# Tridiagonalization of a 1024 x 1024 matrix: order of a step, who stores w, and which sums share a product of ones

**Profile.** The page is one execution under the profiler, slowest core; times in us unless marked ns, Lnnn a source line. Parts: engine busy times, 40 slices in busy tenths (PEclk is TensorE's granted clock), DMA queues, the critical chain, the costliest instruction groups (busy, mean ns, idle before and its releaser), DMA issues. The chain is left out here.

```text
span 10084.1 us, 264375 instructions
## 1 busy us (share of the span) xinstructions
PE 5919.7 (59%) x90802; PEld 4968.5 (49%) x90802; DVE 7637.3 (76%) x39530; ACT 2853.4 (28%) x11797; POOL 3498.2 (35%) x14586
## 2 busy tenths in 40 slices
PE   5889888888777777777666665520000000027866
PEld 5778877777777676666555554410000000014433
DVE  6777777778888888888888888878888888963022
ACT  2222232223333322333333333312223334500100
POOL 2333444443333333444444455521113235600000
PEclk5555555555555555555555555555555555569988
DMA  0000000000000000000000000000000000000000
GB/s 23 1 1 1 1 1 1 1 1 1 1 1 1 1 1 1 1 1 1 1 1 1 1 1 1 1 3 1 0 0 0 0 0 0 0 10 0 19 17 17
DMA packets 103507, 30.07 MB, mean 3 GB/s; under 512 B 81587, under 2 KB 99763, under 8 KB 102838
## 3 DMA queue, kind: packets, MB, share of 16 engines
q1 hardware_dynamic: 102838, 23.96, 1.1%
HBM read 17.31 MB, written 6.64 MB: 2 GB/s over the span
## 5 line engine op out<-in xcount | busy, mean ns | idle before, releaser
L467 PEld LDWEIGHTS banks<-xe,parts 128*128 128x128 bf16 x78336 | 2424.3, 106 | 282.7 <-DVE xe L222 226.1
L467 PE MATMUL banks<-xe,parts 128*128 128x3 bf16 x78336 | 2382.0, 167 | 193.2 <-DVE xe L222 156.3
L473 PE MATMUL banks<-dots,ones 128*128 128x1 f32 x2048 | 600.5, 362 | 902.4 <-DVE dots L145 902.4
L473 PEld LDWEIGHTS banks<-dots,ones 128*128 128x128 f32 x2048 | 513.1, 311 | 989.9 <-DVE dots L145 989.9
L1419 PE MATMUL row<-ident,key 128*128 128x128 f32 x48 | 11.8, 428 | 1528.7 <-DVEq L1345 1528.7
L560 POOL TENSOR_TENSOR pivot_sn<-ident,sn 128x1 f32<-128x1 f32 x1024 | 194.3, 190 | 1758.0 <-DVE sn L252 1758.0
L1419 PEld LDWEIGHTS row<-ident,key 128*128 128x128 f32 x48 | 9.4, 223 | 1533.3 <-DVEq L1345 1533.3
L462 PE MATMUL banks<-dots,ones 128*128 128x1 f32 x2048 | 600.8, 362 | 257.7 <-POOL dots L594 155.2
L488 PE MATMUL banks<-cpart,ones 128*128 128x32 f32 (+3 forms) x2048 | 706.8, 446 | 49.6 <-DVE cpart L230 42.5
L1650 POOL TENSOR_TENSOR B<-B 128x256 f32<-128x256 f32 (+2 forms) x252 | 303.7, 1205 | 1101.2 <-ACT B L1635 1101.2
L462 PEld LDWEIGHTS banks<-dots,ones 128*128 128x128 f32 x2048 | 513.4, 311 | 345.1 <-POOL dots L594 227.7
(11 more groups left out here) (638 smaller groups left out, 15760.0 us busy)
## 6 DMA issues: line engine op xcount, KB each, us to landing
B<-in_adj_dram SPq DMA_DIRECT2D x2, 4096.0 KB, 13.6
B<-in_x_dram SPq DMA_DIRECT2D x8, 512.0 KB, 7.3
out_dram<-B SPq DMA_DIRECT2D x8, 512.0 KB, 6.4
colidx<-index_dram SPq DMA_DIRECT2D x1, 513.0 KB, 3.7
etab_all<-e_row SPq DMA_DIRECT2D x1, 512.5 KB, 3.4
tmp<-scr SPq DMA_DIRECT2D x1, 512.0 KB, 5.3
v_dram<-VW SPq DMA_DIRECT2D x16, 32.0 KB, 2.4
B<-v_dram SPq DMA_DIRECT2D x1, 512.0 KB, 3.6
```

The lines of the kernel that those rows point to most:

```text
L467: last = nc.tensor.matmul(av[:, bo, 0:SPLIT], parts[:, k, bi, bo * P:(bo + 1) * P], xe[:, bi, :], start=(k == 0 and bi == kb), stop=(k == ...
L473: nc.tensor.matmul(f_ps, ones[:, :], dots[:, :], start=True, stop=True).then_inc(f_ready, 1)
```

**Timings so far.**

| what | before |
|---|---|
| time, median of 3 | 10107.8 us (10102.76 to 10115.36) |
| profiled execution, its own time | 10085.93 us |
| its span | 10084.1 us |
| TensorE clock granted, mean | 0.55 |
| busy PE / VectorE / ScalarE / GpSimd | 59% / 76% / 28% / 35% |

**Task.**

```python
L_norm = d_inv_sqrt[:, None] * (jnp.diag(deg) - A) * d_inv_sqrt[None, :]   # 1024 x 1024
_, U = jnp.linalg.eigh(L_norm)
agg = jnp.einsum('mn,bnd->bmd', U.T, features)                             # 8 x 1024 x 128
out = jax.nn.relu(agg @ W1 + b1) @ W2 + b2
x = layernorm(x + jnp.einsum('nm,bmd->bnd', U, out))
x = layernorm(x + L1(x))       # a graph layer with three weights and a mask of adj
```

**Modification.**

- For one to five blocks VectorE stores w of the last step in one operation, after the last split of x; GpSimd's two operations and the wait for them stay only for six to eight blocks.
- The pair that the reciprocals read no longer passes through a guard. A second copy of the shift, `sn_safe`, with the guard added, is made beside it, and the pair's second element comes from that.
- For one to five blocks the order of VectorE's operations changes, among them: the factor on ax (`scale_ax`) goes ahead of `scale_xg`, and y is made after both. GpSimd makes scol before zc, and u waits for the dot instead of for ax.
- For six blocks xg is made ahead of the sum of the product.
- For eight blocks at w = 16 and 32 and seven blocks at w = 16 (`together`), norm, pivot and the panel's sums go through one product of ones. `cpart` and `part` become one tile for this. Here `correct` goes ahead of the shift.

```diff
+        def together(n, w):
+            return n * w <= (n - 6) * P
...
+                                def store_w(t, s, i):
+                                    dve.wait_ge(a_ready, t + 1)
+                                    STT(out=wcol(B, s, i), in0=vcol(B, s, i), scalar=minus_2a[:, 0:1], in1=minus_gucol(B, s, i), op0=ALU.mult, op1=ALU.subtract).then_inc(w_done, 1)
...
+                                def safe_shift_of(has_pair):
+                                    ch.reach(has_pair)
+                                    return ch.done(STT(out=sn_safe[:, :], in0=half[:, :], scalar=pair[:, 0:1], in1=zero[:, :], op0=ALU.mult, op1=ALU.add))
...
-                                def second_of_pair():
-                                    return ch.done(STT(out=pair[:, 1:2], in0=sn[:, :], scalar=al_ps, in1=sn[:, :], op0=ALU.add, op1=ALU.mult))
-
-                                def guard_pair(has_pair):
-                                    ch.reach(has_pair)
-                                    TS(pair[:, :], pair[:, :], zero[:, 0:1], None, ALU.max).then_inc(g_ready, 1)
+                                def second_of_pair(has_safe):
+                                    ch.reach(has_safe)
+                                    STT(out=pair[:, 1:2], in0=sn_safe[:, :], scalar=al_ps, in1=sn_safe[:, :], op0=ALU.add, op1=ALU.mult).then_inc(g_ready, 1)
...
                                 if n <= C_FIRST:
...
                                     has_split = split_x()
-                                    dve.wait_ge(w_done, t + 1)
                                     split_rest(has_split)
+                                    if not first:
+                                        store_w(t - 1, *((s, i - 1) if i else (s - 1, SEG - 1)))
                                     has_pair = from_root()
                                     correct()
+                                    has_safe = safe_shift_of(has_pair)
                                     shift_of(has_pair)
                                     sum_correction()
-                                    pivot_of_v()
-                                    has_pair = second_of_pair()
+                                    second_of_pair(has_safe)
                                     dve.wait_ge(av_ready, t + 1)
                                     has_summed = sum_av()
-                                    guard_pair(has_pair)
+                                    pivot_of_v()
                                     finish_ax(has_summed)
                                     reciprocals()
                                     dot_ax()
-                                    scale_r()
-                                    scale_xg(scale_gs())
-                                    has_y = finish_y()
+                                    has_r = scale_r()
+                                    dve.wait_ge(column_ready, 3 * t + 3)
+                                    has_gs = scale_gs()
+                                    has_rax = scale_ax(has_r)
+                                    scale_xg(has_gs)
+                                    has_y = mask_y(has_rax)
+                                    dve.wait_ge(f_ready, t + 1)
                                     ch.reach(has_y)
-                                    dve.wait_ge(f_ready, t + 1)
                                     next_x().then_inc(x_new, 1)
                                     next_begun().then_inc(begun_x, 1)
                                 else:
...
-                                    shift_of(from_root())
-                                    pivot_of_v()
-                                    guard_pair(second_of_pair())
-                                    dve.wait_ge(w_done, t + 1)
-                                    correct()
-                                    reciprocals()
-                                    sum_correction()
+                                    has_pair = from_root()
+                                    if together(n, w):
+                                        dve.wait_ge(w_done, t + 1)
+                                        correct()
+                                        has_safe = safe_shift_of(has_pair)
+                                        shift_of(has_pair)
+                                        sum_correction()
+                                        pivot_of_v()
+                                        second_of_pair(has_safe)
+                                        reciprocals()
+                                    else:
+                                        shift_of(has_pair)
+                                        has_safe = safe_shift_of(has_pair)
+                                        pivot_of_v()
+                                        second_of_pair(has_safe)
+                                        dve.wait_ge(w_done, t + 1)
+                                        correct()
+                                        reciprocals()
+                                        sum_correction()
                                     has_r = scale_r()
                                     if n <= WHOLE_DOT:
+                                        scale_xg(scale_gs())
                                         dve.wait_ge(av_ready, t + 1)
                                         finish_ax(sum_av())
                                         dot_ax()
-                                        scale_xg(scale_gs())
-                                        has_y = finish_y()
+                                        dve.wait_ge(column_ready, 3 * t + 3)
+                                        has_y = mask_y(scale_ax(has_r))
...
+                                def all_sums():
+                                    pe.wait_ge(norm_ready, t + 1)
+                                    pe.wait_ge(row_ready, t + 1)
+                                    pe.wait_ge(cpart_ready, t + 1)
+                                    nc.tensor.matmul(banks[:, 4, 0:2 * w + 2], ones[:, :], part_c[:, 0:2 * w + 2], start=True, stop=True).then_inc(sum_ready, 1)
...
                                     product_parts(t, bo)
-                                    if n > C_FIRST and bo == kb:
+                                    if together(n, w):
+                                        if bo == kb:
+                                            all_sums()
+                                    elif n > C_FIRST and bo == kb:
                                         sums()
-                                    if n > C_FIRST and bo == kb + 1:
+                                    elif n > C_FIRST and bo == kb + 1:
                                         panel_sums()
...
-                                if not first:
+                                if not first and n > C_FIRST:
                                     store_w(t - 1, B, n, *((s, i - 1) if i else (s - 1, SEG - 1)))
...
                                     pool.wait_ge(column_ready, 3 * t + 1)
+                                    G.tensor_tensor(scol[:, B], column[:, B], sn[:, 0:1].to_broadcast([P, n]), ALU.mult).then_inc(column_ready, 1)
                                     G.tensor_tensor(zc[:, B], column[:, B], zero[:, 0:1].to_broadcast([P, n]), ALU.mult).then_inc(column_ready, 1)
-                                    G.tensor_tensor(scol[:, B], column[:, B], sn[:, 0:1].to_broadcast([P, n]), ALU.mult).then_inc(column_ready, 1)
-                                    pool.wait_ge(column_ready, 3 * t + 3)
-                                    pool.wait_ge(ax_ready, t + 1)
+                                    pool.wait_ge(column_ready, 3 * t + 2)
+                                    pool.wait_ge(dots_ready, t + 1)
                                     G.tensor_tensor(u[:, B], scol[:, B], ax[:, B], ALU.add).then_inc(u_ready, 1)
```

More of the change, by code:

```diff
@@ L97, in tridiagonalize @@
         prod2 = sb("prod2", [P, NB, 2, 2 * PW])
-        cpart, minus_below, scol = sb("cpart", [P, 2, 2 * PW]), sb("minus_below", [P, NB]), sb("scol", [P, NB])
+        part_c, minus_below, scol = sb("part_c", [P, 4 * PW + 2]), sb("minus_below", [P, NB]), sb("scol", [P, NB])
         corr = sb("corr", [P, NB, 2])
@@ L104, in tridiagonalize @@
             "x", "x_rest", "v", "y", "summed", "ax", "column", "zc", "rax", "u", "xg", "av_twice", "below_r", "corr_r", "known", "junk", "junk2"))
-        part, pair, rec = sb("part", [P, 2]), sb("pair", [P, 2]), sb("rec", [P, 2])
-        root, rinv, sgn, half, sn, zero, r, gs, minus_2a, minus_gg, minus_g, pivot_sn, pivot_u, pivot_c, partial, dots, dots2, tiny = (sb(n, [P, 1]) for n in (
-            "root", "rinv", "sgn", "half", "sn", "zero", "r", "gs", "minus_2a", "minus_gg", "minus_g", "pivot_sn", "pivot_u", "pivot_c", "partial", "dots", "dots2", "tiny"))
+        part = part_c[:, 0:2]
+        pair, rec = sb("pair", [P, 2]), sb("rec", [P, 2])
```

(44 more changed lines are left out.)

2 lines of the change are left out of this document (removed).

**Predicted.** The prediction took a chain through VectorE, TensorE and back, once per each of 1024 steps, as the bound. Its terms, 80 + 51 + 36 - 12 = 155 us less, gave 9953 us, range 9885 to 10035.

**After the run.** Run time went down by 1.6%.

The changed kernel takes 9947.99 us (median of 4, 9940.64 to 9958.62) against 10105.58 us before (median of 4, 10102.76 to 10115.36). The ratio is 0.984, 95% interval 0.9825 to 0.9856: 157.6 us less. The forecast was 9953 us.

What follows compares the result with a forecast made beforehand.

Steps and rivals of the forecast that it cites:

- One product of ones less in 96 steps: Eight blocks at w = 16 and 32, seven at 16: saves at most 0.46 us each; 0.37 us taken, 36 us.
- The wait for w: One to five blocks: VectorE's last split of x waits for GpSimd's w, 144.6 us in 430 waits; 80 us gained.
- The tail: Step's end, one to five blocks: earlier y gains, u's later start delays next sums; net 0.08 us in 640 steps, 51 us.
- The guard against the second shift: On VectorE, the pair's guard goes and a second shift comes: even, about nothing.
- 12 us for added issue on VectorE: Added issue on VectorE takes 12 us off the forecast gain.
- The feared way to slower: Where VectorE bounds, store and second shift add 166 us in 640 steps; others return only 100: 10174 us; slower chance 0.06.

**Why the prediction was right, and where its terms were not.**

The forecast was 155 us less than before, 9953 us, and the measured time is 9947.99 us, 157.6 us less. By the profiled executions the stages with one to five blocks give 80 us of 135.5, and there the main cause is this: with one to three blocks two chains of about the same length ran through each step. One is VectorE's own row of operations. The other goes from the correction through GpSimd to the product for s2 (the sum behind minus_2a, the factor of w), and by the store of w back to VectorE's last split of x. The change shortens the first, by the exchange of the guard and the earlier x, and takes the second off by VectorE's own store of w. With four and five blocks the big product, which no longer waits for w, comes on top. The prediction named the store of w and the earlier x; it put the guard at nothing. The sum came out better than its terms, and that is luck.

The two halves of a step with one to three blocks show the main cause, in us, summed over 384 steps of the traces:

| kernel | product of the dot to the next reciprocal of the root | from there to the product of the dot |
|---|---|---|
| before | 1040.6 | 773.8 |
| before, w stored by VectorE | 1029.9 | 772.5 |
| before, guard exchanged | 1106.3 | 720.0 |
| changed | 1041.2 | 723.2 |
| changed, w stored by GpSimd | 1098.7 | 718.3 |
| changed, old order of xg and the product with r | 1090.0 | 726.1 |

The whole gain of these stages, 50 us by these sums, stands in the second half, and of the two parts that were added alone only the exchange of the guard shortens that half (54 us). That edit also moved the pivot of v behind the sum of the product, and no run took the two apart. The first half stays as it was only because VectorE stores w and x comes earlier: taking either back lengthens it by 49 to 58 us. Alone in the kernel before, w on VectorE made these stages 11 us shorter and the exchange of the guard 10 us longer; the whole change makes them 49 us shorter.

**One product of ones less in 96 steps, 36 us forecast.** Right. Eight blocks at w = 16 and 32 and seven at w = 16 give 36 us, and with two products of ones put back the kernel's span grows by 33.5 us. The big product resumes 0.43 to 0.46 us after a product of ones, with one or two of them. At eight blocks and w = 32 the common product waits for the panel's sums on VectorE: it starts 0.87 us after the big product, where the one for norm and pivot started after 0.66 us, and the step saves 0.24 us in place of 0.42.

**The wait for w, 80 of 144.6 us forecast.** The mechanism was right and the size depended on the rest. Added to the kernel before, VectorE's store alone brings 39 us (ratio 0.9963), and 25 us by the traces. The forecast had read 0.43 us from one step with five blocks at w = 16; in the median step there the big product starts 0.41 us after the panel's product of ones in place of 0.62 us, so 0.21 us. At w = 32 nothing comes through, since the panel's product holds the big one as long. The prediction had said that little of the wait comes through with one to three blocks, and alone that holds: 11 us there. In the changed kernel it does not hold: giving w back to GpSimd costs 99.4 us, 51 us of it by the traces with one to three blocks. The wait was 144.6 us in the kernel before and is 309.1 us with w given back, as x comes earlier and w later: with five blocks minus_2a starts 1.65 us after the product of the dot in place of 1.46 us, and GpSimd's second operation at 2.26 in place of 2.07 us. At w = 32 the big product then starts at 2.71 us and with VectorE's store at 2.47 us; in the kernel before both gave 2.61 us. The parts do not add up singly.

**The tail, 0.08 us in 640 steps, 51 us forecast.** The two halves of this step are both there, and both larger. The earlier y brings x from 0.89 to 0.64 us after the product of the dot with five blocks, and from 0.86 to 0.74 us with three. With the old order of xg and the product with r (rax) the kernel takes 88.9 us more. Against it, u's wait for the dot moves the product for s2 from 0.75 to 0.94 us with five blocks, and the next step's sums stand behind it on TensorE: 1.48 us after the product of the dot before, 1.50 us now. So where VectorE waits for the root the earlier x brings nothing by itself. Where VectorE has no idle time (w = 64) it about pays for the store of w, which VectorE has taken over: with three blocks the reciprocal of the root starts 2.46 us after the product of the dot in both kernels. With u waiting for ax the sums come at 1.29 us with five blocks, and the kernel is 57.8 us faster still by the traces (ratio 0.9801 in place of 0.984).

The Trainium skill, "Perfetto Trace Analysis", section "The 4-stage abstract model", has an instruction wait for its semaphores as a stage ahead of its execution. The trace fits that: with five blocks norm and pivot are there about 0.2 us before the sums start, and these start only after the product for s2 that waits ahead of them.

**The guard against the second shift, nothing forecast.** Wrong. The prediction counted operations, one for one. It should have followed dependences: the guard waited for the second element, which waited for the shift, while the safe shift is made beside the shift. With six blocks at w = 64 VectorE's correction for the panel starts 0.75 us after the shift with the guard and 0.49 us without. Exchanged alone in the kernel before, this is worth 0.22% (ratio 0.9978): 13.6 us with seven blocks and 15.9 us with six, at w = 48 and 64, where VectorE sets the end. With one to five blocks it is worth nothing alone, and that is a gain hidden by the other chain: with one to three blocks VectorE's second half gets 54 us shorter, but the time from the start of the correction's sum on VectorE to the product for s2 stays (three blocks at w = 16: 1.93 and 1.90 us) while that to the product of the dot falls from 1.12 to 0.94 us. So w comes later in the step, and the wait for it grows from 144.6 to 224.4 us. In the changed kernel that wait is gone and the 50 us come through. No run put the guard back into the changed kernel, so its worth there as a time is open.

With six blocks the changed kernel gives the gain back: its steps at w = 64 are 7.10 us, with the guard's exchange alone 6.79 us, before 7.04 us. The traces show by what. In the changed kernel gs and xg stand ahead of the sum of the product, which starts 1.49 us after the pair's reciprocals in place of 1.10 us, and the next x comes only 0.08 us sooner after the product of the dot.

**12 us for added issue on VectorE.** Not measured by itself. The forecast for one to five blocks was 80 + 51 - 12 = 119 us, and the traces show 80 us. The missing terms elsewhere (13 us with seven blocks at w = 48 and 64) and the difference between profiled and timed executions (135.5 and 157.6 us) hid this. On a second chip the change was worth 152.1 us (9948.85 us against 10100.96 us). So the sum agrees with one term right, two that depend on each other, and one missed.

The feared way to slower, two added operations of 0.13 us that the gains do not cover, did not come: the guard's leaving paid for the second shift and more, and the earlier x for the store of w.

**What to carry to other kernels.**

On an in-order queue, ask of each reordered operation whether its consumer stands ahead of another's: an operand made later for a product off the path delays the product on the path behind it. Take parts out of the finished change as well as adding them to the old kernel: here the store of w was worth 39 us one way and 99 us the other. Where two chains are about equally long, a part that shortens one of them shows nothing alone; look at the halves of a step in the trace before you call it worthless. When an operation is exchanged for another, compare what each waits for, not their number.

**What the runs showed of the hardware.**

A wait on VectorE for something long done is not free. Added ahead of xg in 620 of 640 steps, for a semaphore that had been reached 3.1 us or more before, it moved xg from 0.25 to 0.32 us after gs and x by 0.05 to 0.09 us, and took 30 to 40 us (10092.02 us on one chip with before at 10093.21 us; 10061.96 us without it, with before at 10100.96 us).

VectorE's small operations overlap when neither waits for the other. From the changed kernel, three blocks at w = 64:

```profile
4870.38 0.23 DVE L289 SCALAR_TENSOR_TENSOR gs<-rec,half 128x1 f32<-128x1 f32 x1
...
4870.53 0.21 DVE L310 SCALAR_TENSOR_TENSOR rax<-ax,r,zc 128x3 f32<-128x3 f32 x1
...
4870.67 0.22 DVE L295 TENSOR_SCALAR xg<-minus_below,gs 128x3 f32<-128x3 f32 x1
4870.69 0.30 ACT L481 ACTIVATE WVn<-u,minus_g 128x3 f32<-128x3 f32 x1
4870.74 0.19 POOL L635 TENSOR_TENSOR pivot_u<-u,pivot_sn 128x1 f32<-128x1 f32 x1
4870.80 0.15 DVE L314 TENSOR_TENSOR y<-rax,nmask 128x3 f32<-128x3 f32 x1
```

Each starts 0.13 to 0.15 us after the one ahead, though each lasts 0.21 to 0.23 us, and y starts 0.06 us after rax has ended. In the old order xg comes right after gs, on which it depends, and y right after rax, on which it depends; in the new order an operation that waits for neither stands between the two of each pair. From the start of gs to that of y it was 0.65 us in the run with the old order and is 0.42 us. The Trainium skill, "VectorE: DVE Perf Modes", section "Two Vector instructions with no wait between them", has only a held instruction wait until every earlier one has finished, and another may start sooner; the trace agrees, 0.14 us from start to start against 0.21 us for which an operation lasts.
